# Explicit step lists for every engine, with overlapping chunks, a convolution shared by three engines, and expert pairs interleaved over the partitions

## The chip, the cores and the metric

The kernel runs on the 8 cores of one Trainium2 chip. Each core takes 4 of the 32 images; there is no exchange between cores. The metric is the device time of the slowest core in microseconds (us); here it is the median of 3 runs. One execution was also taken by the profiler.

## The reference, cut to what matters

Input `x` is 32 x 64 x 56 x 56 in float32 (images, channels, height, width).

```python
x = x + conv_ref(ln_c(x))              # attention on pooled grids
t = x as tokens (B, 56*56, 64)
t = t + moe(ln_t(t))                   # 8 experts, top 2
```

The attention part pools each normalised image to grids of 16x16 (queries) and of 11x11, 8x8, 6x6 and 4x4 (237 keys), adds to each grid a depthwise 3x3 convolution of itself, normalises over the channels, projects, attends with 8 heads of 8 channels, projects again and enlarges the 16x16 result to 56x56 bilinearly:

```python
q = pool(x, 16);  q = q + dwconv3x3(q);  q = layernorm(q) @ qw.T
p = [pool(x, n) + dwconv3x3(pool(x, n)) for n in (11, 8, 6, 4)]
k, v = layernorm(concat(p)) @ kvw.T
o = softmax(q @ k.T * HD**-0.5) @ v;  o = resize(o @ projw.T + projb)
```

The expert part, for each token:

```python
probs = softmax(tokens @ router_w.T);  rw, re = top_k(probs, 2);  rw /= rw.sum()
out = tokens
for e in range(8):
    h = gelu(tokens @ w1[e] + b1[e])               # exact gelu
    out = out + combine[:, e] * (h @ w2[e] + b2[e])
```

## The kernel before

A core holds its 4 images as 2 pairs: the 128 partitions are 2 images x 64 channels. A pair's 3136 pixels are 7 chunks of 448, a chunk 4 tiles of 112 pixels. So there are 14 chunks for each core.

Stage 1 makes the attention of both pairs. For each chunk, PE (TensorE) centres and transposes (L442, step "center"), ACT (ScalarE) squares, DVE (VectorE) sums and normalises (L829, L837), PE multiplies by a pool table (L470, "normalize"); 28 tiles accumulate all five grids of a pair in one bank. ACT copies the grids out ("evac", L652 to L661). The convolution goes tap by tap: DVE takes the 16x16, 11x11 and 8x8 grid in three instructions a tap (L785, L788), POOL (GpSimd) the two small ones (L804 to L817). Then come the statistics over channels (L480, L485, "gcen", "gvar"), projections (L492 to L520), scores (L406) with their maxima on DVE (L883), the maxima's transposition (L566, "shift"), the exponent scores (L413), `exp` on ACT (L708), the value product (L578, "pv"), the denominators' reciprocal on ACT, the division on POOL (L941) and the output projection (L593, "oproj"). Score banks and exponent banks are two each, so a score waits for the maximum two before it. `warm` steps multiply without a use for the result.

Stage 2 goes over the 14 chunks. For chunk c, PE multiplies the tokens with the first layer of two experts at a time for one image (a unit; 8 units a chunk; two float32r products, L1020), ACT applies gelu (L1124), DVE multiplies by the tokens' expert weights ("weigh", L1183), PE multiplies by the second layer (L1040) into one bank, and DVE adds the sum to the image (L1260); then it is stored (L1441). The expert weights are needed on 64 partitions of an expert each: shares of a chunk go to DRAM (L1416) and come back by eight broadcasting transfers (L1428). In the same loop the next chunks are prepared: resize (L987) and add (L1162) for chunk c+3, centring (L962), squares, routing by two maxima (L1193 to L1212), scaling (L1239), high and low parts (L1090, L1276), transposition back (L999) for c+2, shares as rows (L973, L1082, L1083) for c+1. Units use 4 banks and 4 buffers in turn.

What sets the order: stage 1 follows four lists written out by hand (`ORDER_PE`, `ORDER_ACT`, `ORDER_DVE`, `ORDER_POOL`), stage 2 one fixed body for each chunk (`stage2_pe` and its like). Every engine takes its own list in order and waits at semaphores; SP issues all transfers in order. The experts of chunk 0 begin when the PE list is at its end, behind the output projection of pair 1.

## Time and profile before

| what | value |
|---|---|
| median of 3 runs | 326.38 us (325.77 to 327.68) |
| the profiled execution's own time | 324.93 us |
| its span, slowest core | 322.7 us (cores 317.1 to 322.7) |
| mean granted clock of the cores | 0.868 to 0.888 |
| PE busy | 270.4 us (84%) |
| DVE, ACT, POOL busy | 216.0 (67%), 163.1 (51%), 109.9 us (34%) |
| moved by DMA | 37.87 MB |

The span is from the first to the last instruction of the slowest core; the execution's own time has 2.2 us more around it. Busy time of an engine is not time that it sets: where every engine is below its share, look for what ended the idle time before an instruction. PE's matmuls overlap in the records, so their starts are a better measure than their lengths.

### The profile page before, as it was taken

How to read it: one execution, taken by the hardware profiler on the slowest of the kernel's cores; microseconds unless marked ns; L12 is line 12 of the kernel's file. 1: busy time of each engine (PE TensorE's matmuls, PEld its weight loads, DVE VectorE, ACT ScalarE, POOL GpSimd, SP SyncE). 2: the span in 40 equal slices, each digit the busy share in tenths (PEclk: the TensorE clock that was granted, in tenths of full speed). 3: DMA queues.
4: the chain of work that ended last, by engine and by line, in shares of the span. 5: the costliest groups of instructions: out<-in, count | busy, mean ns of one | idle time of the engine just before them, and what ended most of it. 6: DMA issues, size and time to landing. Idle time of an engine off the chain costs nothing.

```text
span 322.7 us, 4681 instructions; the slowest of 8 cores (317.1 to 322.7 us)
## 1 busy us (share of the span) xinstructions
PE 270.4 (84%) x1440; PEld 178.7 (55%) x1440; DVE 216.0 (67%) x499; ACT 163.1 (51%) x364; POOL 109.9 (34%) x230
## 2 busy tenths in 40 slices
PE   5499958357776886869999998999999999998896
PEld 5499937244343744558556465455555554664442
DVE  0355974988246434684887978878878878788453
ACT  1345334114652237356585575575665765755642
POOL 5004961500011002564354354444353442544200
PEclk9879978555957566766999999999999999999999
DMA  7997000000000000037769669469488487595691
GB/s 172 285 323 242 6 1 0 0 0 2 0 0 2 0 1 2 0 58 180 156 154 210 139 159 223 116 151 233 96 192 187 123 211 161 121 234 122 149 237 47
DMA packets 23641, 37.87 MB, mean 117 GB/s; under 512 B 3568, under 2 KB 22864, under 8 KB 23376
## 3 DMA queue, kind: packets, MB, share of 16 engines
q1 hardware_dynamic: 23616, 37.56, 49.0%
q8 instruction: 12, 0.20, 0.3%
q14 instruction: 13, 0.11, 0.1%
HBM read 33.94 MB, written 3.61 MB: 116 GB/s over the span
## 4 chain that ended last, share of the span: by engine, by line
PE 40%; DVE 25%; ACT 12%; issue 9%; POOL 7%; DMA 5%; SPq 1%; DVEq 0%; POOLq 0%; ACTq 0%
DVE prob L1183 9%; PE ps L1040 6%; PE ps L1020 4%; PE ps L470 4%; PE ps L962 4%; DVE pick L1209 4%; PE ps L578 4%; DMA xp<-in_x 3%; PE ps L406 3%; ACT prob L708 3%; PE ps L442 2%; PE ps L593 2%; ACT ps L1124 2%; PE ps L973 2%; ACT shares L1083 2%
## 5 line engine op out<-in xcount | busy, mean ns | idle before, releaser
L1124 ACT ACTIVATE ps<-ps,b 128x448 f32<-128x448 f32 x112 | 63.2, 605 | 26.8 <-PE ps L1020 26.7
L1040 PE MATMUL ps<-prob,w 128*64 128x448 f32 x224 | 65.2, 565 | 9.1 <-DVE prob L1183 9.1
L1020 PE MATMUL ps<-us,w1h 128*128 128x448 f32 x112 | 47.0, 420 | 0.0
L1183 DVE TENSOR_TENSOR prob<-ps,early 128x448 f32<-128x448 f32 x56 | 32.7, 617 | 14.6 <-ACT ps L1124 11.5
L1020 PE MATMUL ps<-us,w1l 128*128 128x448 f32 x112 | 41.5, 371 | 0.0
L1183 DVE TENSOR_TENSOR prob<-ps,prob 128x448 f32<-128x448 f32 x56 | 32.6, 617 | 11.9 <-ACT ps L1124 8.9
L1020 PEld LDWEIGHTS ps<-us,w1h 128*128 128x128 f32 x112 | 21.3, 190 | 29.8 <-issue 19.7
L708 ACT ACTIVATE prob<-ps 119x512 f32<-119x512 f32 (+1 forms) x32 | 17.7, 594 | 33.3 <-PE ps L413 33.2
L1040 PEld LDWEIGHTS ps<-prob,w 128*64 128x64 f32 x224 | 16.3, 134 | 31.7 <-DVE prob L1183 23.3
L1276 POOL TENSOR_TENSOR uts<-sq,uts 112x512 fp32r<-112x512 f32 x14 | 17.8, 1269 | 28.4 <-ACT uts L1090 28.4
L406 PE MATMUL ps<-qk 32*128 32x238 f32 x64 | 16.0, 459 | 13.5 <-DVE negmax L883 9.3
L883 DVE TENSOR_REDUCE negmax<-ps 128x2 f32<-128x474 f32 x32 | 19.4, 646 | 7.4 <-PE ps L406 7.2
L1269 POOL TENSOR_TENSOR rstd<-varr,misc 112x8 f32<-112x8 f32 x14 | 23.1, 1648 | 1.1
L1020 PEld LDWEIGHTS ps<-us,w1l 128*128 128x128 f32 x112 | 21.4, 191 | 1.0
L406 PEld LDWEIGHTS ps<-qk 32*128 32x128 f32 x64 | 11.2, 291 | 19.2 <-issue 16.5
L829 DVE TENSOR_REDUCE ssq<-sq 112x8 f32<-112x512 f32 x14 | 9.3, 680 | 18.4 <-ACT sq L629 18.4
L442 PE MATMUL ps<-center,xp 128*112 128x128 f32 x112 | 16.8, 307 | 4.4 <-DMA xp<-in_x 4.3
L413 PE MATMUL ps<-qk 32*119 32x256 f32 (+1 forms) x64 | 13.8, 432 | 6.5 <-ACT prob L708 6.5
L1097 ACT ACTIVATE top<-top 112x8 f32<-112x8 f32 x13 | 2.7, 209 | 32.7 <-POOL top L1284 32.7
L470 PE MATMUL ps<-poolm,xn 112*128 112x168 f32 x112 | 19.2, 330 | 0.0
L470 PEld LDWEIGHTS ps<-poolm,xn 112*128 112x128 f32 x112 | 18.5, 212 | 1.0 <-issue 1.0
L442 PEld LDWEIGHTS ps<-center,xp 128*112 128x112 f32 x112 | 15.5, 206 | 5.0 <-DMA xp<-in_x 4.9
...
## 6 DMA issues: line engine op xcount, KB each, us to landing
early<-rows SPq DMA_DIRECT2D x56, 224.0 KB, 5.7
prob<-rows SPq DMA_DIRECT2D x56, 224.0 KB, 5.5
xp<-in_x SPq DMA_DIRECT2D x14, 224.0 KB, 8.9
out_x<-xp SPq DMA_DIRECT2D x14, 224.0 KB, 3.9
...
poolm<-in_k_pool SPq DMA_DIRECT2D x1, 1286.2 KB, 10.8
...
```

Source lines behind the costliest of these rows:

```text
L406: return nc.tensor.matmul(bank(P_S + n % 2, 128, NKE, 256 * g), qk[r, p, b, g, 128 * qt:128 * qt + 128], qk[r, p, b, g, NQ:NTE], start=Tru ...
L413: return nc.tensor.matmul(bank(P_E + n % 2, KEYS[kt], NQ, NQ * g), qk[r, p, b, g, at:at + KEYS[kt]], qk[r, p, b, g, 0:NQ], start=True, sto ...
L442: i = pe.matmul(bank(P_TOK[n % DEEP], TILE, 128, 128 * j), xp[:, p, at:at + TILE], center[:, 0:128], start=True, stop=True)
L470: i = pe.matmul(place.rearrange("p (a r) -> p a r", a=2)[:, :, 0:G1], xn[:, (CHUNKS * p + k) % DEEP, 128 * j:128 * j + 128], poolm[:, loc: ...
L708: act.activation(prob[0:n, b, u, a, :, :].rearrange("p g q -> p (g q)"), bank(P_E + a, n, 2 * NQ), ACT.Exp, scale=SCALE).then_inc(prob_rea ...
L883: dve.tensor_reduce(negmax[:, b, qt, :, row:row + 1], src, AX_X, ALU.max, negate=True).then_inc(max_ready, 1)
L1020: i = pe.matmul(bank(P_Z[u % 4], 128, CHUNK), w[:, 128 * e:128 * e + 128], us[:, (CHUNKS * p + k) % RING, b, :], start=(w is w1h), stop=(w ...
L1040: pe.matmul(ps[C * b:C * b + C, P_Y, 0:CHUNK], w2[:, e, :], hidc[:, u % 4, :], start=False, stop=(e == EPAIRS - 1), skip_group_check=True) ...
L1124: act.activation(z, z, ACT.Gelu, bias=b1[:, e:e + 1]).then_inc(hid_ready, 1)
L1183: dve.tensor_tensor(hidc[:, u % 4, :], bank(P_Z[u % 4], 128, CHUNK), weights[chunk % 2][:, u, :], ALU.mult).then_inc(hidc_ready, 1)
L1269: pool.tensor_tensor(rstd2[:, :], varr[:, :], misc[0:TILE, M_NEGHALF:M_NEGHALF + G], ALU.pow).then_inc(rstd2_ready, 1)
L1276: pool.tensor_tensor(uts[:, :, :, C:2 * C].rearrange("p j b c -> p (j b) c"), ut[:, :, :, :].rearrange("p j b c -> p (j b) c"), uts[:, :, ...
```

## The change

Each engine, and SP, gets one list of steps for the whole program: an entry part (`ORDER_...`) that reaches into the first chunks of stage 2, and a body (`BODY_...`) that is repeated from chunk 2 on with the chunk number added. A step stands in the body with an offset, so that one body holds steps of three or four chunks: PE multiplies units 0 and 1 of the next chunk before the last second-layer products of this one. The experts of chunk 0 begin right behind the value product of pair 1; the output projection of pair 1 is done after the first units of chunk 1. Its denominators go through DRAM (`sums_out`, `sums_in`, a reciprocal on DVE in another layout, `parts_out`, `parts_in`).

The pool table holds for each tile only the columns that the tile touches, and is already divided (2320 columns where there were 2940); its transfer stands behind the seven chunks of pair 0. The convolution of the 16x16 grid is nine scaled copies on ACT that POOL adds up; ACT makes the small grids' products of pair 0 as well, which DVE sums in one instruction; DVE keeps the 11x11 and 8x8 grids. The cast of the resize table goes from DVE to POOL. The two head groups' maxima stand in one tile, so their transposition is two products, not four. Scores and exponent scores are single steps; pair 1 has three exponent banks. The weighted units have 8 buffers instead of 4.

The two experts of a unit are interleaved over the partitions (expert 0 on even ones, expert 1 on odd ones), by the layout of `w1`, `b1` and `w2`. So one transfer spreads the weights of a unit pair over all 128 partitions: four a chunk with rows of 896 elements, where there were eight with rows of 448. The store of the shares is two transfers.

```diff
+ENTRY = 2
+ALL = PAIRS * CHUNKS
...
+HIDC = 8
...
-LARGE_POOLS, SMALL_POOLS = (0, 1, 2), (3, 4)
+MIDDLE_POOLS, SMALL_POOLS = (1, 2), (3, 4)
+SMALL_ON_ACT = (0,)
...
+BODY_PE = [
+    ("first", 1, 5), ("resize", 4), ("first", 1, 6), ("first", 1, 7), ("second", 1, 0), ("second", 1, 1),
+    ("first", 2, 0), ("back", 3), ("first", 2, 1), ("second", 1, 2), ("second", 1, 3), ("centre2", 4), ("rows", 3),
+    ("first", 2, 2), ("first", 2, 3), ("first", 2, 4), ("open", 2),
+]
...
+BODY_DVE = [
+    ("scale_tokens", 3, 1), ("top", 3, 2), ("weigh", 1, 4), ("weigh", 1, 5), ("top", 3, 3), ("top", 3, 4),
+    ("top", 3, 5), ("weigh", 1, 6), ("weigh", 1, 7), ("attention", 4), ("split_attention", 5), ("y", 1),
+    ("weigh", 2, 0), ("weigh", 2, 1), ("ssq2", 4), ("top", 4, 0), ("top", 4, 1), ("weigh", 2, 2), ("weigh", 2, 3),
+    ("scale_tokens", 4, 0),
+]
...
+        P_TOK, P_POOL, P_GEN, P_PV = (0, 7, 6), 1, 2, 2
+        P_S, P_E, P_IDLE = (4, 5), ((6, 7), (6, 7, 1)), 3
...
+            if p == 0:
+                after(pe, xn_ready, PAIRS * CHUNKS)
+                after(pe, prob_ready, 8 * b + n - 1)
+            else:
+                after(pe, prob_ready, HALVES + max(8 * b + n - 2, 0))
+                if b == 0 and n == 2:
+                    after(pe, qk1_ready, 4)
...
+                elif s[0] == "plane":
+                    tap = s[2]
+                    if tap == 0:
+                        act.wait_ge(padded_ready, p + 1)
+                        act.wait_ge(made, CONVW_MADE)
+                        conv_product(p, 0, tap, grids[:, p, 0:NQ]).then_inc(plane_ready, 1)
+                    else:
+                        turn = (TAPS - 1) * p + tap - 1
+                        after(act, plane_added, turn - 2)
+                        conv_product(p, 0, tap, planes[:, turn % 3, :]).then_inc(plane_ready, 1)
...
+                elif s[0] == "plane_sum":
+                    tap, turn = s[2], (TAPS - 1) * p + s[2] - 1
+                    after(pool, plane_ready, TAPS * p + tap + 1)
+                    if tap > 1:
+                        after(pool, plane_added, turn)
+                    total = grids[:, p, 0:NQ]
+                    pool.tensor_tensor(total, total, planes[:, turn % 3, :], ALU.add).then_inc(plane_added, 1)
...
+                elif s[0] == "resize_made":
+                    pool.wait_ge(resize_in, 16)
+                    pool.tensor_copy(resize[:, :], raw_resize).then_inc(resize_made, 1)
...
+                elif s[0] == "small_sum":
+                    turn = SMALL_ON_ACT.index(p) + 1
+                    after(dve, small_planes_ready, TAPS * turn)
+                    dve.tensor_reduce(grids[:, p, GRID_AT[3]:NTOK], small_planes[:, :, :].rearrange("p t n -> p n t"), AX_X,
+                                      ALU.add).then_inc(small_summed, 1)
...
+        def conv_product(p, i, tap, dst):
+            dst = dst.rearrange("p (h w) -> p h w", w=POOLS[i])
+            return nc.scalar.activation(dst, conv_source(p, i, tap), ACT.Identity if tap == 0 else ACT.Copy,
+                                        **({"bias": convb[:, i:i + 1]} if tap == 0 else {}), scale=convw[:, i, tap:tap + 1])
...
+        def normalise(p, b):
+            pool = nc.gpsimd
+            if p == 0:
+                after(pool, drec_ready, b + 1)
+            else:
+                after(pool, parts_in, 64)
+            after(pool, op_ready, upto(1, p, 0))
+            pool.tensor_tensor(onorm[:, b, :], osum[:, b, :], drec[:, :] if p == 0 else den[:, b, :],
+                               ALU.mult).then_inc(on_ready, 1)
...
+            after(pe, us_ready, 2 * c + b + 1)
+            if c == 0 and u == 0:
+                pe.wait_ge(made, B2_MADE)
+                after(pe, max_ready, HALVES * PAIRS)
+                after(pe, prob_ready, HALVES * PAIRS)
+                after(pe, osum_ready, 2 * PAIRS)
+            after(pe, hidc_ready, UNITS * c + u - 3)
...
+            if u % 2 == 0:
+                dve.wait_ge(weights_ready[c % 2][u // 2], 16 * (c // 2 + 1))
+            if c == 0 and u == 0:
+                dve.wait_ge(pv_ready, 4 * PAIRS)
+            after(dve, w2_done, UNITS * c + u - HIDC + 1)
+            dve.tensor_tensor(hidc[:, u % HIDC, :], bank(P_Z[u % 4], 128, CHUNK), weights[c % 2][:, u, :],
+                              ALU.mult).then_inc(hidc_ready, 1)
...
+        def repeated(steps):
+            return [(s[0], c + s[1], *s[2:]) for c in range(ENTRY, ALL + 3) for s in steps if c + s[1] < ALL]
...
+            def spread_shares(c, e):
+                slot = c % 2
+                after(sp, hidc_ready, UNITS * (c - 2) + 2 * e + 2)
+                if c == 0:
                     sp.wait_ge(proj_ready, PAIRS)
                     sp.wait_ge(vp_ready, PAIRS)
-                if chunk == 1:
+                if c == 1:
                     sp.wait_ge(pv_ready, 4 * PAIRS)
-                sp.wait_ge(stored, 16 * (chunk + 1))
-                for half in range(2):
-                    for b in range(2):
-                        for odd in range(2):
-                            first = EXPERTS * b + 4 * half + odd
-                            sp.dma_start(weights[slot][64 * odd:64 * odd + 64, 4 * half + b:4 * half + b + 3:2, :],
-                                         rows_dram[slot, first:first + 3:2, :].partition_broadcast(64)
-                                         ).then_inc(weights_ready[slot][half], 16)
-            spread_shares(0)
-            for p in range(PAIRS):
-                for k in range(CHUNKS):
-                    if p < PAIRS - 1 or k < CHUNKS - 1:
-                        spread_shares(CHUNKS * p + k + 1)
-                    sp.wait_ge(y_ready, p * CHUNKS + k + 1)
-                    at = slice(k * CHUNK, (k + 1) * CHUNK)
-                    sp.dma_start(out_dram[p, :, at], xp[:, p, at]).then_inc(out_done[k], 16)
+                sp.wait_ge(stored, 32 * (c + 1))
+                rows = rows_dram[slot].rearrange("(e o b) n -> e o (b n)", e=EPAIRS, b=2)
+                sp.dma_start(weights[slot][:, 2 * e:2 * e + 2, :].rearrange("p b n -> p (b n)"),
+                             rows[e].partition_broadcast(64)
+                             ).then_inc(weights_ready[slot][e], 16)
...
+                    elif s[0] == "sums_out":
+                        sp.wait_ge(osum_ready, 2 * PAIRS)
+                        sp.dma_start(sums_dram, osum[HD:HD + 97:32, :, :].rearrange("p b n -> p (b n)")
+                                     ).then_inc(sums_out, 16)
...
+                    elif s[0] == "parts_in":
+                        sp.wait_ge(parts_out, 16)
+                        sp.wait_ge(dlog_ready, 2)
+                        for j in range(4):
+                            sp.dma_start(den[32 * j:32 * j + 32, :, :].rearrange("p b n -> p (b n)"),
+                                         parts_dram[j, :].partition_broadcast(32)).then_inc(parts_in, 16)
```

The order of PE in stage 2 before, from one third-expert product on (names with `w1h`, `w1l` are first-layer products, `w2` second-layer ones, `share` the shares' rows):

```order
L1040 MATMUL ps<-prob,w2 64x448 x2
L987 MATMUL ps<-resize,osplit 128x448 x2
L999 MATMUL ps<-eye,uts 128x112 x8
L1040 MATMUL ps<-prob,w2 64x448 x2
L1020 MATMUL ps<-us,w1h 128x448
L1020 MATMUL ps<-us,w1l 128x448
L1020 MATMUL ps<-us,w1h 128x448
L1020 MATMUL ps<-us,w1l 128x448
L962 MATMUL ps<-center,xp 112x144 x4
L973 MATMUL ps<-eye,share 128x112 x4
```

And now:

```order
L1280 MATMUL ps<-prob,w2 64x448 x4
L1258 MATMUL ps<-us,w1h 128x448
L1258 MATMUL ps<-us,w1l 128x448
L1243 MATMUL ps<-eye,uts 128x112 x8
L1258 MATMUL ps<-us,w1h 128x448
L1258 MATMUL ps<-us,w1l 128x448
L1280 MATMUL ps<-prob,w2 64x448 x4
L1205 MATMUL ps<-center,xp 112x144 x4
L1216 MATMUL ps<-eye,share 128x112 x4
L1258 MATMUL ps<-us,w1h 128x448
L1258 MATMUL ps<-us,w1l 128x448
L1258 MATMUL ps<-us,w1h 128x448
```

Second-layer products now stand four in a row, and a unit of the next chunk stands on each side of the transposition (`eye,uts`), ahead of the last four.

The order of DVE before, around the add of the experts' sum (the second `xp<-ps,xp`; `prob<-ps,prob` and `prob<-ps,early` are weighings):

```order
L1183 TENSOR_TENSOR prob<-ps,early 128x448 x2
L1162 TENSOR_TENSOR xp<-ps,xp 128x448
L1260 TENSOR_TENSOR xp<-ps,xp 128x448
L1183 TENSOR_TENSOR prob<-ps,prob 128x448 x2
L1222 TENSOR_REDUCE ssq<-sq 112x8
L1224 COPY logit<-ps 112x64
L1183 TENSOR_TENSOR prob<-ps,prob 128x448
L1193 TENSOR_REDUCE top<-logit 112x8
L1195 TENSOR_TENSOR pick<-logit,top 112x64
L1183 TENSOR_TENSOR prob<-ps,prob 128x448
L1201 TENSOR_TENSOR pick<-pick,misc 112x64
L1203 TENSOR_REDUCE top<-pick 112x8
```

And now:

```order
L1429 TENSOR_TENSOR prob<-ps,early 128x448 x2
L1355 TENSOR_TENSOR xp<-ps,xp 128x448
L1437 TENSOR_TENSOR xp<-ps,xp 128x448
L1429 TENSOR_TENSOR prob<-ps,prob 128x448 x2
L1397 TENSOR_REDUCE ssq<-sq 112x8
L1399 COPY logit<-ps 112x64
L1367 TENSOR_REDUCE top<-logit 112x8
L1369 TENSOR_TENSOR pick<-logit,top 112x64
L1377 TENSOR_TENSOR pick<-pick,misc 112x64
L1379 TENSOR_REDUCE top<-pick 112x8
L1429 TENSOR_TENSOR prob<-ps,prob 128x448 x2
L1414 TENSOR_TENSOR sq<-ps,rstd 112x256 x2
```

The two weighings behind the add are kept; the third and fourth moved behind the first four routing steps and stand together.

The order of PE at the end of stage 1 before (`prob,val` is the value product, `wp,onorm` the output projection):

```order
L987 MATMUL ps<-resize,osplit 128x448 x2
L578 MATMUL ps<-prob,val 32x256 x16
L449 MATMUL ps<-eye 128x128 x2
L999 MATMUL ps<-eye,uts 128x112 x8
L962 MATMUL ps<-center,xp 112x144 x4
L449 MATMUL ps<-eye 128x128 x2
L973 MATMUL ps<-eye,share 128x112 x4
L987 MATMUL ps<-resize,osplit 128x448 x2
L593 MATMUL ps<-wp,onorm 128x64 x8
L999 MATMUL ps<-eye,uts 128x112 x8
L1020 MATMUL ps<-us,w1h 128x448
```

And now:

```order
L1243 MATMUL ps<-eye,uts 128x112 x8
L706 MATMUL ps<-prob,val 32x256 x8
L1205 MATMUL ps<-center,xp 112x144 x4
L1216 MATMUL ps<-eye,share 128x112 x4
L540 MATMUL ps<-qk 118x256 x4
L1231 MATMUL ps<-resize,osplit 128x448 x2
L1268 MATMUL ps<-us,stack 128x448 x2
L1271 MATMUL ps<-shares,b2s 128x448
L540 MATMUL ps<-qk 118x256 x2
L706 MATMUL ps<-prob,val 32x256 x16
L1243 MATMUL ps<-eye,uts 128x112 x8
L1258 MATMUL ps<-us,w1h 128x448
```

Between the last value product and the first `w1h` product a resize, two transpositions, a centring, the shares' rows and the output projection stood; one transposition is left, and most of the others moved ahead of the value product.

## Rows read from the trace of the kernel before

**Rows 1.** The page's head: span of the slowest core.
```profile
span 322.7 us, 4681 instructions; the slowest of 8 cores (317.1 to 322.7 us)
```
**Rows 2.** The page: granted TensorE clock in 40 equal slices, in tenths.
```profile
PEclk9879978555957566766999999999999999999999
```
**Rows 3.** Timeline of DVE, L1260: start, length (us), form [idle before, releaser].
```profile
160.53 0.62 DVE L1260 TENSOR_TENSOR xp<-ps,xp 128x448 f32<-128x448 f32 x1 [0.53 <-PE ps L1040]
...
223.74 0.62 DVE L1260 TENSOR_TENSOR xp<-ps,xp 128x448 f32<-128x448 f32 x1 [0.53 <-PE ps L1040]
236.36 0.62 DVE L1260 TENSOR_TENSOR xp<-ps,xp 128x448 f32<-128x448 f32 x1 [0.53 <-PE ps L1040]
...
299.71 0.62 DVE L1260 TENSOR_TENSOR xp<-ps,xp 128x448 f32<-128x448 f32 x1 [1.06 <-PE ps L1040]
...
319.53 0.63 DVE L1260 TENSOR_TENSOR xp<-ps,xp 128x448 f32<-128x448 f32 x1 [1.06 <-PE ps L1040]
```
**Rows 4.** One chunk's window: busy PE, PEld, DVE, ACT, POOL; clock, DMA share, GB/s.
```profile
223.00:235.61 12.61, 11.83 (x59) 7.03 (x57) 10.15 (x26) 7.94 (x18) 5.50 (x12) 1.00 0.68 148
```
**Rows 5.** Timeline of PE in that chunk.
```profile
230.49 0.47 PE L1020 MATMUL ps<-us,w1h 128*128 128x448 f32 x1
230.81 0.37 PE L1020 MATMUL ps<-us,w1l 128*128 128x448 f32 x1
231.01 0.37 PE L1020 MATMUL ps<-us,w1h 128*128 128x448 f32 x1
...
231.52 1.16 PE L1040 MATMUL ps<-prob,w 128*64 128x448 f32 x4
232.60 0.67 PE L987 MATMUL ps<-resize,osplit 128*128 128x448 f32 x2
...
234.82 1.50 PE L1040 MATMUL ps<-prob,w 128*64 128x448 f32 x4 [0.78 <-DVE prob L1183]
```
**Rows 6.** Timeline of DVE in and behind that chunk.
```profile
231.57 1.11 DVE L1209 TENSOR_TENSOR pick<-pick,top 112x64 f32<-112x64 f32 x1
...
237.60 1.16 DVE L1183 TENSOR_TENSOR prob<-ps,prob 128x448 f32<-128x448 f32 x2 [0.61 <-ACT ps L1124]
```
**Rows 7.** Timeline of PE, DVE and POOL in the first 80 us.
```profile
17.76 3.74 PE L470 MATMUL ps<-poolm,xn 112*128 112x168 f32 x16
...
45.02 1.98 PE L480 MATMUL ps<-early,center 128*128 128x493 f32 x2 [2.67 <-POOL early L817]
...
37.34 6.03 DVE L788 SCALAR_TENSOR_TENSOR early<-early,convw 128x256 f32<-128x256 f32 x18
...
59.55 1.21 DVE L883 TENSOR_REDUCE negmax<-ps 128x2 f32<-128x474 f32 x2 [0.29 <-PE ps L406]
...
77.07 2.02 DVE L847 CAST resize<-prob 128x3584 fp32r<-128x3584 f32 x1
...
33.69 1.47 POOL L810 TENSOR_TENSOR small_sum<-small_sum,small_term 128x72 f32<-128x72 f32 x1
...
36.21 0.34 POOL L810 TENSOR_TENSOR small_sum<-small_sum,small_term 128x72 f32<-128x72 f32 x1
...
44.82 0.61 POOL L756 CAST sel<-prob 128x512 fp32r<-128x512 f32 x1
```
**Rows 8.** Timeline of PE and DVE from stage 1 into stage 2.
```profile
129.65 3.57 PE L578 MATMUL ps<-prob,val 119*32 119x256 f32 x32
...
141.27 3.68 PE L593 MATMUL ps<-wp,onorm 128*128 128x64 f32 x16 [0.61 <-POOL onorm L941]
...
146.12 0.72 PE L1020 MATMUL ps<-us,w1h 128*128 128x448 f32 x1
...
148.52 1.16 DVE L1183 TENSOR_TENSOR prob<-ps,early 128x448 f32<-128x448 f32 x2 [3.11 <-DMA early<-rows]
```
**Rows 9.** The page, DMA issues: count, KB each, median us to landing.
```profile
early<-rows SPq DMA_DIRECT2D x56, 224.0 KB, 5.7
prob<-rows SPq DMA_DIRECT2D x56, 224.0 KB, 5.5
```

1065 lines of the change are left out of this document (561 added, 504 removed).

## The prediction

> **What bounds the kernel now.** I read five views, in this order. The busy shares and the span give 322.7 us on the slowest core [rows 1]; the granted clock in 40 slices [rows 2] is at its full level from the middle of the span on and lies near its half level (0.5 of full) in much of slices 12 to 20. The timeline then splits the span in two. The first expert product (L1020) starts at 146.12 [rows 8]; all before it is stage 1. The last add of a chunk's experts (L1260) starts at 160.53 for chunk 0 and at 319.53 for chunk 13 [rows 3].
>
> Stage 2 is periodic: 160.53 to 299.71 are 11 chunks, 139.18 us, so 12.65 each, two neighbours are 12.62 apart (223.74, 236.36) [rows 3]. In such a period PE is busy 11.83, DVE 10.15, ACT 7.94 and POOL 5.50 of 12.61 us, and the DMA engines 68% of it [rows 4]. No engine is full. PE's gaps are one wait of 0.78 for DVE, about 0.5 more inside the product that follows it (1.50 instead of 0.9 to 1.1, since the second operand is not weighted yet) [rows 5]; DVE waits for PE before the add (0.53) and for ACT's gelu behind it (0.61) [rows 3, 6]. The bound is the hand-over PE, ACT, DVE, PE inside one chunk, in orders that leave nothing of another chunk to do.
>
> Stage 1 is a chain of small steps with PE often at half clock. Its marks: first pooling product 17.76, the group statistics of image pair 0 (L480) 45.02 after POOL's small convolution, first maxima (L883) 59.55 [rows 7], last attention-value product (L578) of pair 1 129.65 to 133.22, output projection of pair 1 141.27 to 144.95, first experts 146.12, where DVE then waits 3.11 us for the first spread weights [rows 8].
>
> **The change, part by part, against the execution's own time, 324.93 us.**
>
> *Entry of stage 1.* The pool table falls from 2940 to 2320 columns and is loaded behind all seven chunks of pair 0. Before, the first pooling product begins at 17.76 with four centring chunks queued in front, at half clock. I take 15 for it: six chunks are now centred while the table lands. Bounds: not before 12 (a smaller table behind 0.9 MB more input), not after 18. From there to the grids PE has seven pooling steps at 8 products each; a product of 168 columns becomes one of 56 to 104, and it can't go below the weight load beside it. I count 0.9 to 1.8 a step by clock, and the grids 5 us earlier.
>
> *Convolution.* It now runs on three engines. DVE had 18 steps of 27 on the way, here 18 in 6.03 us [rows 7]; it keeps two grids of three. ACT makes the 16x16 grid's nine products and the 6x6 and 4x4 ones of pair 0, POOL only adds eight planes instead of 19 small steps. POOL's steps of pair 0 are slow: the same small add takes 1.47 at 33.69 and 0.34 at 36.21 [rows 7], slow when a DVE tap runs beside it. Eight plane additions at 0.65 (the cast of 512 elements takes 0.61) are 5.2 at best and 11 at the slow row's price. ACT's part (9 planes, 18 small ones, three squares and statistics between) I put at 9, so grids to L480 fall from 14 us to about 11, and L480 from 45.02 to 37. Bounds 34 and 42.
>
> The Trainium skill, "SBUF — State Buffer", section "Who interferes with whom", says that a VectorE instruction with two SBUF inputs blocks a GpSimd instruction that reads SBUF, and the other way round. The rows at 33.69 and 36.21 agree; by the rule the plane additions and the moved resize cast (below) would each delay DVE's taps, and L480 would be at 42, the late bound.
>
> *Attention of pair 0.* L480 to the first maxima took 14.53 (45.02 to 59.55); three pooling steps no longer stand in front of the projection: I take 13.5, so 50.5. From there DVE needed until 77.07 for 16 maxima and the other pair's taps, and a cast of 2.02 [rows 7]. The cast goes to POOL (0.61 for 512 elements, so some 4.3 for 3584, not on the path unless it meets DVE). Sixteen maxima at 0.6, nine taps at 0.5 instead of eight at 1.0 (6.03 for six of them [rows 7]), two qk copies and an addition: 16.5 us, and single scores instead of pairs keep DVE fed. The end of this part moves from 79.7 (77.07, the cast and an addition) to 67.5: 12 us early.
>
> *Attention of pair 1.* The same gain is carried; there is no second one, as PE does projection, values and scores between. But routing of chunks 0 and 1 now stands in it. Behind the last maxima DVE has two chunks of routing, some 4.6 us each (10.15 of a period less eight weightings at 0.58 at most and two adds at 0.62, [rows 3, 4, 6]), PE two centrings and a transposition, and each waits once for POOL and ACT. I put the last L578 end from 133.22 to 121.5, by 12 early.
>
> *Entry of stage 2.* Before, 12.9 us lie between the last L578 and the first L1020: centring, routing of chunk 1, POOL, projection of pair 1 (3.68 at half clock). In the new list only one transposition stands between, and the projection comes 1.5 chunks later, its denominators inverted through DRAM. I take 2 us: first L1020 at 123.5, 22.6 early. The denominators' way is four transfers behind one another, some 14 us, and there are about 20 us of expert work before the projection; if it comes late, PE stands in front of it, by at most 5 us. From first product to first add was 14.41 (146.12 to 160.53) and included the 3.11; now chunk 1's first units and three chunks' routing stand in it and I take 15.5. First add: 139.0, 21.5 early. Bounds 130 and 149: all my stage 1 steps right and no wait, or half of them lost.
>
> *The period.* Before: [rows 5] an expert product takes 0.20 in a row of its kind (230.81 to 231.01) and 0.32 when it is first (230.49 to 230.81), and about as much is lost on leaving. PE changed kinds ten times a chunk and now changes six times: 0.1 each, 0.4 off. PE without its waits is 12.61-0.78-0.5-0.4 = 10.9. DVE has 10.15 of work, of which one step of 1.11 [rows 6] that takes a quarter of that elsewhere; so 9.4 to 10.5 with gaps. The first two units of the next chunk are now multiplied before the last two second-layer products, so DVE's work behind its add is ready: the 0.61 goes. What is late next is the routing chain: transposition, two copies, centring, square, sum, four small steps and two weightings, scaling, high and low part, transposition again: about 10.6 us with 0.1 for each hand-over, since the banks are shared. Three candidates at 10.6 to 10.9 that disturb each other: I take 11.4. Bounds: 10.8, and 12.6 as before (0 gained).
>
> Ten periods of 11.4, then 11.0, 9.0 and 8.6 as centring, resize and rows fall away: 142.6 against 159.00 before: 16.4 less. In the last chunk DVE had waited for weights. A spread now is four transfers of 448 KB instead of eight of 224 KB (about 5.6 us from issue to landing [rows 9]); the bytes are the same, 68% of 12.61 = 8.6 us of a period [rows 4], and 8.6 is below 11.4. So I give it nothing of its own.
>
> Sum: 324.93 - 21.5 - 16.4 = 287.0. The median of the three runs lies 1.45 above the profiled execution; I predict 288.
>
> **Rivals.** (A) *The routing chain sets the period.* For it: its length, 10.6, is within 0.3 of PE's; POOL's low part or a wait for gelu makes it 12.2. Then 10 x 0.8 = 8 more: 296. Against: every link has other work beside it. (B) *Stage 1 gives little.* Its orders are tight, and PE at half clock makes each product twice as long: [rows 2] show 0.5 where PE is fed in pieces, and the idle warm-up products are gone. With the first L1020 at 133 instead of 123.5: 298. (C) *Better:* period 10.9 and first L1020 at 118: 288-5-5.5 = 277. (D) *Slower than before:* the spreads become the bound. A period waits for its weights if 1.8 MB take longer than it; to lose the 21.5 us and the 16.4 us, 38 in all, ten periods must be 3.8 longer, 15.2 us, and the spread's 8.6 us must become 15.2. It decides above 11.4. For it: each transfer now reads only two DRAM rows 64 times over. Against: rows are longer, 3584 bytes, and the count of pieces halves; I'd expect no loss. Time 327 or more. (E) *It doesn't do what it says:* the first experts wait in their place for pair 1's end all the same, and chunks don't overlap; then only the 12 us of stage 1 come: 314.
>
> **How the numbers follow.** The forecast 0.45; A 0.17, B 0.16, C 0.12, D 0.03, E 0.03, and 0.04 for a result within 0.5% of before or mixed worse ones. The range that holds 8 in 10 takes the forecast's own 283 to 293, A, B and most of C: 276 to 303. A measurement of this kernel tells 0.5% (1.6 us). Faster by more: all but D and half of the rest, 0.95; within: 0.02; slower: 0.03.
>
> **What would show it.** L480 near 37 and the first maxima near 50; the first expert product within 3 us of the last L578 of pair 1, near 123; its projection without a wait of PE; adds of chunks 11.4 apart, PE's busy share above 95% in a period, no DVE wait behind the add. A period at 12 with PE waiting for POOL's low part would be A; a first expert product at 133 with granted clock 0.5 before it B; DVE waits for weights in every chunk D. It is wrong if the period is above 12.2 or the first add after 149.

## The result, and the profile after

The changed kernel takes 278.46 us (median of 4 runs, 277.17 to 280.03) against 327.03 (325.77 to 333.53) on the same chip: ratio 0.853, 95% interval 0.847 to 0.859, some 48 us faster. A fourth execution of the kernel before, the 333.53, lifts its median from the 326.38 given further up. The forecast was 288 with a range of 276 to 303: the direction and the range held, the value is 9.5 us too high.

The head of the page, the busy line and the granted clock in 40 slices (a slice is 6.9 us now, 8.1 before):

```profile
span 276.7 us, 4765 instructions; the slowest of 8 cores (272.0 to 276.7 us)
...
PE 245.0 (89%) x1380; PEld 167.7 (61%) x1380; DVE 197.6 (71%) x478; ACT 169.7 (61%) x388; POOL 112.1 (41%) x228
...
PEclk9979789955597555879999999999999999999999
```

The span falls by 46.0 us from [rows 1]. The clock line is like [rows 2]: between slices 9 and 16 TensorE still runs mostly at its half level, 1.2 GHz, though that stretch is shorter.

The marks of stage 1, in the timeline of PE, POOL and DVE (start, length, engine, line, what, idle time before and its releaser). They answer to [rows 7, 8]: L604 is the pooling product (L470 before), L619 the group statistics (L480), L1091 the maxima (L883), L706 the attention-value product (L578), L1258 the first expert layer (L1020), L1280 the second (L1040).

```profile
16.84 1.92 PE L604 MATMUL ps<-poolm,xn 112*128 112x88 f32 x16
...
25.54 0.45 ACT L818 ACTIVATE early<-ps 128x128 f32<-128x128 f32 x2 [2.92 <-PE ps L604]
...
35.12 5.58 POOL L1164 TENSOR_TENSOR early<-early,planes 128x256 f32<-128x256 f32 x6 [4.17 <-ACT planes L1022]
...
118.90 3.38 PE L706 MATMUL ps<-prob,val 119*32 119x256 f32 x32 [0.69 <-ACT prob L895]
...
139.00 0.62 DVE L1437 TENSOR_TENSOR xp<-ps,xp 128x448 f32<-128x448 f32 x1 [0.85 <-PE ps L1280]
```

The last L706 ends at 122.28, one transposition (L1243) follows, and the first expert product is at 123.15. The first add (L1437) is at 139.00, exactly the forecast, which is partly luck: this is the slowest core, the other seven have it between 134.3 and 138.3 (mean of all eight 136.4).

The steady part, one chunk in the timeline of PE, then of ACT and DVE, and its window (busy PE, PEld, DVE, ACT, POOL; clock, DMA share, GB/s), beside [rows 3 to 6]:

```profile
193.01 1.23 PE L1205 MATMUL ps<-center,xp 128*112 128x144 f32 x8
...
194.91 0.36 PE L1258 MATMUL ps<-us,w1h 128*128 128x448 f32 x1
195.11 0.36 PE L1258 MATMUL ps<-us,w1l 128*128 128x448 f32 x1
...
196.74 0.57 PE L1231 MATMUL ps<-resize,osplit 128*128 128x448 f32 x2
197.43 0.44 PE L1258 MATMUL ps<-us,w1h 128*128 128x448 f32 x1
197.71 0.37 PE L1258 MATMUL ps<-us,w1l 128*128 128x448 f32 x1
197.96 0.45 PE L1258 MATMUL ps<-us,w1h 128*128 128x448 f32 x1
...
198.53 1.72 PE L1280 MATMUL ps<-prob,w 128*64 128x448 f32 x8
200.19 0.47 PE L1258 MATMUL ps<-us,w1h 128*128 128x448 f32 x1
...
203.64 0.50 PE L1205 MATMUL ps<-center,xp 128*112 128x144 f32 x2
...
194.28 0.60 ACT L1292 ACTIVATE sq<-ps 112x512 f32<-112x512 f32 x1 [1.49 <-PE ps L1205]
...
193.15 0.62 DVE L1437 TENSOR_TENSOR xp<-ps,xp 128x448 f32<-128x448 f32 x1 [0.84 <-PE ps L1280]
...
194.91 0.69 DVE L1397 TENSOR_REDUCE ssq<-sq 112x8 f32<-112x512 f32 x1
...
196.67 1.15 DVE L1429 TENSOR_TENSOR prob<-ps,early 128x448 f32<-128x448 f32 x2
...
203.78 0.62 DVE L1437 TENSOR_TENSOR xp<-ps,xp 128x448 f32<-128x448 f32 x1 [0.84 <-PE ps L1280]
...
193.15:203.78 10.63, 10.51 (x58) 6.73 (x59) 9.41 (x26) 7.89 (x17) 5.50 (x14) 1.00 0.58 193
```

The period is 10.63 where it was 12.62. PE is busy 10.51 of it and shows no wait, but its starts show one: the expert products of a row follow each other at 0.20 (194.91, 195.11), while the resize of two products (196.74) takes 0.69 to the next start, and three products behind it 0.28, 0.25 and 0.28. The products at 197.43 and 197.96, of units 6 and 7, each begin 0.14 after DVE ends a weighting (196.67, x2: ends at 197.29 and 197.82); they write into the banks that these weightings read. DVE shows one wait, 0.84 in front of the add, and none for gelu behind it. Its sum of squares (L1397) begins 0.03 after the square on ACT ends (194.28 + 0.60).

So one loop passes through three engines, counted from the start of a centring: 1.27 to the square, 1.90 to its sum, 4.81 to the end of the weighting of unit 3, 4.95 to the product of unit 7 on PE, and 5.68 of products more to the next centring, 10.63 together. The experiments below are read against this loop.

From the first add to the last at 273.58 are 134.6 us, 159.0 before: stage 2 gives 24.4 us and stage 1 with the entry 21.5.

The chain that ends the kernel passes through the spread weights of the last chunk (start, length, what):

```profile
261.77 5.41 DMA prob<-rows
267.18 0.04 DVEq L486
```

### The profile page after: what moved, and what is told of

Read it like the earlier page. It is cut to its first block, busy times and chain, and to the rows that moved or that the text cites. A ratio compares the mean times of both kernels' runs of the same rounds, so it can differ in the third digit from the quotient of the medians.

```text
span 276.7 us, 4765 instructions; the slowest of 8 cores (272.0 to 276.7 us)
## 1 busy us (share of the span) xinstructions
PE 245.0 (89%) x1380; PEld 167.7 (61%) x1380; DVE 197.6 (71%) x478; ACT 169.7 (61%) x388; POOL 112.1 (41%) x228
## 4 chain that ended last, share of the span: by engine, by line
PE 64%; DVE 14%; ACT 8%; issue 5%; POOL 4%; DMA 4%; SPq 0%; POOLq 0%; DVEq 0%; ACTq 0%
PE ps L1280 15%; PE ps L1258 14%; PE ps L1205 6%; PE ps L706 4%; PE ps L1243 4%; DVE negmax L1091 3%; PE ps L1231 3%; PE ps L579 3%; DVE early L980 3%; PE ps L604 3%; PE ps L533 2%; DMA prob<-rows 2%; DMA misc<-in_k_misc 2%; PE ps L770 2%; POOL early L1164 2%
## 5 line engine op out<-in xcount | busy, mean ns | idle before, releaser
L1280 PE MATMUL ps<-prob,w 128*64 128x448 f32 x224 | 48.8, 553 | 0.0
L1258 PE MATMUL ps<-us,w1h 128*128 128x448 f32 x112 | 46.6, 416 | 1.6 <-DVE prob L1429 1.3
L1258 PE MATMUL ps<-us,w1l 128*128 128x448 f32 x112 | 40.9, 365 | 0.0
L1258 PEld LDWEIGHTS ps<-us,w1h 128*128 128x128 f32 x112 | 21.0, 188 | 21.8 <-issue 20.2
L1429 DVE TENSOR_TENSOR prob<-ps,early 128x448 f32<-128x448 f32 x56 | 32.0, 615 | 1.6 <-ACT ps L1336 1.5
L579 PE MATMUL ps<-center,xp 128*112 128x128 f32 x112 | 20.8, 353 | 11.5 <-DVE xn L1043 6.8
L1453 POOL TENSOR_TENSOR uts<-sq,uts 112x512 fp32r<-112x512 f32 x14 | 17.9, 1277 | 24.2 <-ACT uts L1309 24.2
L895 ACT ACTIVATE prob<-ps 119x512 f32<-119x512 f32 (+1 forms) x32 | 17.8, 596 | 14.2 <-PE ps L540 14.1
L579 PEld LDWEIGHTS ps<-center,xp 128*112 128x112 f32 x112 | 18.6, 242 | 12.9 <-issue 8.0
L1280 PEld LDWEIGHTS ps<-prob,w 128*64 128x64 f32 x224 | 13.9, 135 | 20.4 <-issue 14.1
L1091 DVE TENSOR_REDUCE negmax<-ps 128x2 f32<-128x474 f32 x32 | 19.5, 643 | 6.1 <-PE ps L533 5.9
L1258 PEld LDWEIGHTS ps<-us,w1l 128*128 128x128 f32 x112 | 21.2, 189 | 0.7
L533 PE MATMUL ps<-qk 32*128 32x238 f32 x64 | 16.9, 418 | 4.5 <-DVE negmax L1091 3.8
L1205 PEld LDWEIGHTS ps<-center,xp 128*112 128x112 f32 x112 | 15.0, 185 | 8.8 <-DVE xp L1355 6.3
L1292 ACT ACTIVATE sq<-ps 112x512 f32<-112x512 f32 x14 | 8.4, 597 | 18.6 <-PE ps L1205 18.6
L1205 PE MATMUL ps<-center,xp 128*112 128x144 f32 x112 | 18.1, 307 | 1.1 <-ACT us L1329 1.1
L1437 DVE TENSOR_TENSOR xp<-ps,xp 128x448 f32<-128x448 f32 x14 | 8.7, 624 | 12.8 <-PE ps L1280 12.8
L533 PEld LDWEIGHTS ps<-qk 32*128 32x128 f32 x64 | 11.9, 264 | 9.1 <-issue 7.1
```

What stands on the lines that cost most here:

```text
L533: return nc.tensor.matmul(bank(score_bank(p, b, n), 128, NKE, 256 * g), qk[r, p, b, g, 128 * qt:128 * qt + 128], qk[r, p, b, g, NQ:NTE], s ...
L579: i = pe.matmul(bank(P_TOK[n % DEEP], TILE, 128, 128 * j), xp[:, p, at:at + TILE], center[:, 0:128], start=True, stop=True)
L895: act.activation(prob[0:n, b, u, a, :, :].rearrange("p g q -> p (g q)"), bank(exp_bank(p, b, m), n, 2 * NQ), ACT.Exp, scale=SCALE).then_in ...
L1091: dve.tensor_reduce(negmax[:, b, qt, row:row + 2], src, AX_X, ALU.max, negate=True).then_inc(max_ready, 1)
L1205: i = pe.matmul(bank((P_FA, P_FB)[j // 2], TILE, 144, 144 * (j % 2)), xp[:, p, at:at + TILE], center[:, :], start=True, stop=True)
L1258: i = pe.matmul(bank(P_Z[u % 4], 128, CHUNK), w[:, 128 * e:128 * e + 128], us[:, c % RING, b, :], start=(w is w1h), stop=(w is w1l))
```

## The experiments

Two theories for the period stood against each other. *P*: PE's own row of products is the period. *D* or *R*: DVE's list with its one hand-over, or the routing chain that runs through all engines, is. Unless said, each kernel is the changed one with one edit; the first time is the median of its runs; "period" is the distance of two adds in the steady part.

**Eight products fewer on PE.**

```
-            for w in (w1h, w1l):
+            for w in (w1h,):
```

> The changed kernel with the low-part product of the first layer left out (eight products of 128x448 fewer in each chunk; the hidden units are less exact, all else is the same). Theory P, TensorE's own work is the period of 10.64 us: a product in a row takes 0.20, so a chunk has 1.64 us less on PE; the next bound is DVE, 10.63 less its one wait of 0.84, that is 9.8. Period 9.8 to 9.9, time 278.5 - 13 x 0.8 = 268 (266 to 270), PE waits appear before the second-layer products. Theory R, the routing chain of about 10.6 us is as long as PE's work: period stays at 10.5 or above, time 276 to 278.

Measured: 276.74 us, period 10.37. PE lost 1.6 us of work and the period only 0.27. Rows of PE, ACT and DVE:

```profile
198.71 0.47 PE L1258 MATMUL ps<-us,w1h 128*128 128x448 f32 x1
...
201.14 0.53 ACT L1329 ACTIVATE us<-ps 128x448 fp32r<-128x448 f32 x1
...
202.10 1.23 PE L1205 MATMUL ps<-center,xp 128*112 128x144 f32 x8
202.21 0.62 DVE L1437 TENSOR_TENSOR xp<-ps,xp 128x448 f32<-128x448 f32 x1 [0.53 <-PE ps L1280]
```

P falls: PE has idle time now (up to 0.57 in front of unit 6, for DVE's weightings) and the period does not go to 9.8. The loop stays. Its part before unit 7 is as long as it was (1.90 from the centring to the sum of squares), and its part behind loses only 0.27: three low products of 0.20 are gone there, but single products follow each other less closely, and the transposition now waits for POOL's low part (L1453). The time is in R's range, the period 0.13 under R's 10.5. The second tokens copy (L1329) is done at 201.67 and holds nothing, as the centring follows the last second-layer product at 202.10.

**One VectorE step more** (0.62 us, its result unused).

```
+            if u == 2:
+                dve.tensor_tensor(spare[:, :], bank(P_Z[u % 4], 128, CHUNK), weights[c % 2][:, u, :], ALU.mult)
```

> The changed kernel with one more VectorE multiplication of 128x448 (0.61 us) in each chunk, beside the third weighting, its result unused. Theory P, PE's work is the period and DVE has 0.84 us of idle time in front of the add of a chunk: the wait shrinks to about 0.2, period 10.64 to 10.75, time 278.5 to 280. Theory D, DVE's order with its hand-overs is the bound, and the 0.84 only shows where it is handed over: period 11.2, time 278.5 + 13 x 0.6 = 286.

Measured: 283.96 us, period 11.17, +0.54, and the wait in front of the add is unchanged:

```profile
205.28 0.62 DVE L1440 TENSOR_TENSOR xp<-ps,xp 128x448 f32<-128x448 f32 x1 [0.83 <-PE ps L1281]
...
208.81 0.61 DVE L1431 TENSOR_TENSOR spare<-ps,prob 128x448 f32<-128x448 f32 x1
209.34 1.15 DVE L1432 TENSOR_TENSOR prob<-ps,prob 128x448 f32<-128x448 f32 x2
...
210.10 0.45 PE L1259 MATMUL ps<-us,w1h 128*128 128x448 f32 x1 [0.27 <-DVE prob L1432]
```

D's number. The 0.84 is no slack: it is the way from DVE's last weighting over PE's last second-layer products back to the add. The added step moves the next one by 0.53 (208.81 to 209.34; DVE's steps of this size follow each other at 0.53 although each lasts 0.62), and the period grows by the same 0.54. It stands in front of the weightings of units 2 and 3, inside the loop, and none of it was hidden: the loop is the whole period. The profile's chain of releases goes the same way in this run: centring (205.21), square, sum of squares, routing steps, the added step, weightings, the products of units 6 and 7 (210.10), and all of PE's products up to the next centring (216.39).

**One VectorE step shorter.** From chunk 1 on one weighting covers 64 of 448 columns.

```
+            n = 64 if u == 2 and c > 0 else CHUNK
```

> The changed kernel where, from chunk 1 on, one of the eight weightings of a chunk is made over 64 of its 448 columns (its other columns keep the previous chunk's values), about 0.4 to 0.5 us less on DVE. Theory D (DVE's list, 9.8 us of work without a gap, and one hand-over of 0.84 behind its last weighting are the period): period 10.15 to 10.25, time 278.5 - 5 to 6 = 273. Theory P (PE's own work is at 10.5 or more): period not below 10.5, time 277 or more, and DVE's wait in front of the add grows from 0.84 to 1.2.

Measured: 278.30 us, period 10.54. DVE does 0.41 less (0.21 instead of 0.62) and the period falls by 0.10. DVE's wait in front of the add stays at 0.84; a new one appears behind the short step:

```profile
197.33 0.21 DVE L1430 TENSOR_TENSOR prob<-ps,early 128x64 f32<-128x64 f32 x1
197.76 0.62 DVE L1430 TENSOR_TENSOR prob<-ps,early 128x448 f32<-128x448 f32 x1 [0.22 <-ACT ps L1336]
...
198.53 0.44 PE L1258 MATMUL ps<-us,w1h 128*128 128x448 f32 x1 [0.16 <-DVE prob L1430]
```

The weighting of unit 3 now waits for ACT, which makes the gelu of that unit behind the square, two copies of the shares and the gelu of unit 2, and PE's product of unit 7 waits for the weighting. The loop goes over ACT instead of DVE and is 0.1 shorter. So 10.54 is not PE's own work, though P's period and time came (its longer wait in front of the add did not). PE's own work can be read from two kinds of chunk. Every seventh chunk resizes with four products instead of two (0.81 instead of 0.41), and there PE's row has no wait and is 10.56 long (204.21 to 214.77 in this run). An ordinary chunk has 0.4 less: some 10.15, an estimate from these rows.

**DVE works in the gap.**

```
-("attention", 4), ("split_attention", 5), ("y", 1), ("weigh", 2, 0), ("weigh", 2, 1),
+("attention", 4), ("split_attention", 5), ("weigh", 2, 0), ("y", 1), ("weigh", 2, 1),
```

> The changed kernel with one step of the repeated part of DVE's list moved: the first weighting of the next chunk stands in front of the add instead of behind it, so that DVE works while PE ends the last second-layer product. Theory D: the 0.84 wait falls by the 0.53 of that step, period 10.1 to 10.2 if PE's own work is below that, time 273 to 275. Theory P: period stays at 10.5 to 10.64, time 277 to 278.5. If the step waits for its gelu there, period 10.6 or above.

Measured: 277.87 us, period 10.64. The gap is filled and comes back elsewhere:

```profile
204.03 0.63 DVE L1437 TENSOR_TENSOR xp<-ps,xp 128x448 f32<-128x448 f32 x1
...
205.79 0.69 DVE L1397 TENSOR_REDUCE ssq<-sq 112x8 f32<-112x512 f32 x1 [0.60 <-ACT sq L1292]
...
213.75 0.61 DVE L1429 TENSOR_TENSOR prob<-ps,early 128x448 f32<-128x448 f32 x1
214.67 0.62 DVE L1437 TENSOR_TENSOR xp<-ps,xp 128x448 f32<-128x448 f32 x1 [0.31 <-PE ps L1280]
```

P's number, but not its reason. The moved weighting is outside the loop: the sum of squares (L1397) waits for ACT's square whether DVE is free or not, 1.90 after the centring as before, and the period is the loop's 10.64.

**The price of changing kinds on PE.** The second-layer products in four places instead of two; three changes of kind more in a chunk.

```
-("resize", 4), ("first", 1, 6), ("first", 1, 7), ("second", 1, 0), ("second", 1, 1),
-("first", 2, 0), ("back", 3), ("first", 2, 1), ("second", 1, 2), ("second", 1, 3),
+("resize", 4), ("second", 1, 0), ("first", 1, 6), ("first", 1, 7), ("second", 1, 1),
+("first", 2, 0), ("second", 1, 2), ("back", 3), ("first", 2, 1), ("second", 1, 3),
```

> The changed kernel with the same products, but in the repeated part of PE's list the second-layer products stand in four places between other products instead of two, which makes three more runs of products of one kind in a chunk. Theory P with the cost of a change of kinds: entering a run of another kind takes 0.30 instead of 0.20, and leaving costs about as much; three more runs are six more edges of 0.05 to 0.1, so 0.3 to 0.6 more in each of ten periods: period 10.95 to 11.2, time 281.5 to 284. Rival: the edges are hidden by weight loads and waits, period 10.64, time 278.5.

Measured: 286.48 us, period 11.33, more than expected.

```profile
207.26 1.23 PE L1205 MATMUL ps<-center,xp 128*112 128x144 f32 x8
208.82 0.60 PE L1216 MATMUL ps<-eye,share 112*128 112x112 f32 x4 [0.33 <-POOL share L1491]
...
212.41 0.97 PE L1280 MATMUL ps<-prob,w 128*64 128x448 f32 x4
213.31 0.47 PE L1258 MATMUL ps<-us,w1h 128*128 128x448 f32 x1
213.62 0.37 PE L1258 MATMUL ps<-us,w1l 128*128 128x448 f32 x1
```

Here PE's row and one wait are the period. From the centring to the shares' rows are 1.56 instead of 1.07, since the shares on POOL come late: 0.49. What is left, 10.84, is 0.69 more than the 10.15 of PE's row in an ordinary chunk, for three changes: 0.23 each. Its parts are in the rows: four second-layer products take 0.90 by themselves where eight take 1.65, so a second run costs 0.15, and the first-layer product behind it follows at 0.31 instead of 0.20.

**One change of kinds less**, on top of the filled gap.

```
-("first", 2, 0), ("back", 3), ("first", 2, 1), ("second", 1, 2),
+("first", 2, 0), ("first", 2, 1), ("back", 3), ("second", 1, 2),
```

> The changed kernel with the first weighting of the next chunk in front of the add in DVE's repeated list (as in the run before, where the period stayed at 10.64), and in PE's repeated list both first units of the next chunk in a row and the eight transpositions behind them instead of between them: one change of kinds less in a chunk. Theory P, TensorE's own row of products is the period and an edge costs 0.08 to 0.1 on each side: period 10.45 to 10.55, time 276 to 277.5. Rival R, the routing chain (10.37 in the run without the low product) is lengthened by the 0.5 us that the transpositions come later: period 10.64 to 10.9, time 278.5 to 281.

Measured: 278.43 us, period 10.61 to 10.73, at the lower edge of rival R's numbers. The change of kinds saved is worth 0.02 in this place: from the product of unit 7 to the next centring are 5.66 instead of 5.68, as the eight transpositions take 0.86 in front of a second-layer product where they took 0.70. In an ordinary chunk the loop is 10.62. The 10.73 is the chunk with the four-product resize: the centring takes 1.24 to the next product instead of 1.07 in every chunk here, and this one has no wait of PE that absorbs it. With PE's row at 10.15 and DVE's list at 9.8 (10.63 without the wait), what an order could still gain here lies in the loop: up to 0.5 a chunk, an estimate that no run tested.

**The run-ahead undone, PE's list alone.**

```
-("second", 1, 1), ("first", 2, 0), ("back", 3), ("first", 2, 1), ("second", 1, 2), ("second", 1, 3), ("centre2", 4),
+("second", 1, 1), ("back", 3), ("second", 1, 2), ("second", 1, 3), ("first", 2, 0), ("first", 2, 1), ("centre2", 4),
```

> The changed kernel where, in the repeated part of PE's list, the first two units of the next chunk stand behind the last two second-layer products again, as in the kernel before. Theory H, the run-ahead is what lifted the old hand-over bound: DVE waits for gelu behind its add again (0.6 in the kernel before), and PE waits for the weightings before the second-layer products (0.78 plus 0.5 inside the product there); period 11.3 to 11.9, time 286 to 291. Theory K, the gain is the fewer changes between kinds of product and the overlap of routing, not these two units: PE even changes kinds once less here, period 10.5 to 10.7, time 277 to 279.

Measured: 305.18 us, period 13.4 to 14.1 in the steady part of the slowest core, outside both. The rows say where (PE, ACT):

```profile
199.00 0.37 PE L1258 MATMUL ps<-us,w1l 128*128 128x448 f32 x1
201.08 2.01 PE L1205 MATMUL ps<-center,xp 128*112 128x144 f32 x8 [1.72 <-ACT us L1329]
...
199.00 0.61 ACT L1336 ACTIVATE ps<-ps,b 128x448 f32<-128x448 f32 x1 [3.93 <-PE ps L1258]
199.54 0.54 ACT L1329 ACTIVATE us<-ps 128x448 fp32r<-128x448 f32 x1
```

ACT's list still has that unit's gelu in front of the tokens copies, so the whole routing chain waits for two expert products. On this core PE then centres at a granted clock of 0.58 (201 to 203 us; 2.01 instead of 1.23).

**The same with ACT's gelu behind the tokens too.**

```
-("gelu", 2, 7), ("gelu", 3, 0), ("tokens", 4, 0), ("tanh", 4), ("pair", 4), ("tokens", 4, 1), ("gelu", 3, 1),
+("gelu", 2, 7), ("tokens", 4, 0), ("tanh", 4), ("pair", 4), ("tokens", 4, 1), ("gelu", 3, 0), ("gelu", 3, 1),
```

> The changed kernel with the first two units of the next chunk behind the last two second-layer products in PE's repeated list, and ScalarE's first gelu of that chunk behind its tokens copies too, so that the tokens no longer wait for those units. Theory L (the 13.9 us period of the run with PE's list alone came from ScalarE's list, where that gelu stood in front of the tokens): period back to 11.2 to 11.8, time 285 to 292. Theory H2 (the units themselves are what PE and DVE lack): period 13 or more, time above 300.

Measured: 284.46 us (expected 285 to 292), period 11.19. Theory L holds: the run-ahead itself is worth 0.55 a chunk, the rest of the run before was one list out of step with another.

**The merged transfers undone.**

```
-                sp.dma_start(weights[slot][:, 2 * e:2 * e + 2, :]...
+                for b in range(2):
+                    sp.dma_start(weights[slot][:, 2 * e + b, :],
+                                 rows[e][:, CHUNK * b:CHUNK * (b + 1)].partition_broadcast(64)
```

> The changed kernel with each spreading transfer (448 KB, two rows over 128 partitions) cut into two of 224 KB, one for each image of the pair: eight issues a chunk as in the kernel before, same bytes. Theory N, the spreads are hidden in the steady part: the periods stay at 10.64 and the time at 278 to 280; the last chunks, where the queue has no slack, lose up to 1 us. Theory S, the merging is part of the gain: SyncE issues 5.2 us instead of 2.4 and the last weights of a chunk land later, DVE waits for them in the first or the last chunks: 281 to 284.

Measured: 280.93 us, ratio to before 0.861 (0.858 to 0.864), the changed kernel's 0.853 (0.847 to 0.859): 2.5 us slower, with intervals that touch, and between the two expected ranges. On the slowest core the periods stay at 10.64 and the last chunks at 9.51 and 7.01, so theory N holds there. The difference is between the adds of chunk 0 and 1. In the changed kernel they are 11.60 to 11.62 apart on all eight cores. Here three cores have the same, four have 11.9 to 12.8, and the slowest 16.89. Its rows:

```profile
139.55 2.50 POOL L759 TENSOR_TENSOR onorm<-osum,den 128x512 f32<-128x512 f32 x2 [3.79 <-DMA den<-parts_rows]
...
142.19 3.14 PE L770 MATMUL ps<-wp,onorm 128*128 128x64 f32 x16 [1.85 <-POOL onorm L759]
```

and those of the changed kernel:

```profile
138.94 2.54 POOL L759 TENSOR_TENSOR onorm<-osum,den 128x512 f32<-128x512 f32 x2 [0.59 <-DMA den<-parts_rows]
...
143.11 1.89 PE L770 MATMUL ps<-wp,onorm 128*128 128x64 f32 x16
```

Pair 1's denominators share the queue with the spreads of chunk 1. Issued at 131.43 behind four transfers they reach POOL 8.1 us later; in the changed kernel, issued at 132.39 behind two, 6.5. Where they come late PE stands in front of the projection, and on this core its granted clock is then 0.59 and 0.55 (142 to 150 us; 1.00 in the changed kernel). On all eight cores POOL waits longer for them: 1.5 to 3.8 instead of 0.3 to 1.2. The time is that of the slowest core, so the merging buys a margin there. How much of the 2.5 us it is stays open: late denominators stretch this distance with merged transfers as well (13.67 on one core of the run with eight products fewer, 12.68 on one of the run with idle products).

**The first experts held back** until those denominators have landed.

```
-("sums_in", 1), ("store", 1), ("parts_out", 1), ("spread", 1, 0), ("spread", 1, 1), ("parts_in", 1), ("store", 2),
+("sums_in", 1), ("parts_out", 1), ("parts_in", 1), ("store", 1), ("spread", 1, 0), ("spread", 1, 1), ("store", 2),
...
                 after(pe, osum_ready, 2 * PAIRS)
+                after(pe, parts_in, 64)
```

> The changed kernel where TensorE holds the first expert product until the denominators of image pair 1 have come back through DRAM; SyncE issues those four transfers ahead of the spreads of chunk 1 and DVE inverts them earlier, else nothing is moved. Theory E, the overlap of the entry hides this way: sums out and in, inversion, parts out and in take about 13 to 15 us behind the last attention-value product, so the first expert product comes at 136 to 138 instead of 123.15; the routing of chunks 1 and 2 goes on meanwhile, so the first add is 10 to 12 us later (149 to 151), time 288 to 291. Rival F, routing and spreads are what the entry waits for anyway: first add at most 4 us later, 282.

Measured: 295.02 us, first add 155.54, 16.5 us later.

```profile
136.08 0.71 PE L1259 MATMUL ps<-us,w1h 128*128 128x448 f32 x1 [13.71 <-DMA den<-parts_rows]
```

The way of the denominators is 14 us, as expected, and all of it was hidden; the routing did not go on meanwhile, since chunk 2's centring is queued behind the first expert product on PE, and the granted clock was 0.50 from 136 to 140 us. Both make the loss larger than theory E's 10 to 12; their shares are not separated.

**The plane additions nearly left out.**

```
-   pool.tensor_tensor(total, total, planes[:, turn % 3, :], ALU.add)
+   pool.tensor_tensor(total[:, 0:16], total[:, 0:16], planes[:, turn % 3, 0:16], ALU.add)
```

> The changed kernel with GpSimd's eight additions of convolution planes for each image pair made over 16 of 256 columns (the 16x16 grid is incomplete). In the changed kernel six of them take 5.58 us from 35.12 on and VectorE's taps beside them take 0.50 each. Theory S, the two engines slow each other where both read SBUF: with the additions nearly gone the taps take 0.25, ScalarE's last plane (38.8) no longer waits for a free plane buffer, and the group statistics of pair 0 (40.95) start 1.5 to 2.5 us earlier; time 1.5 to 3.5 us less, 275 to 277. Rival A, ScalarE's products are the end of the convolution: the statistics at most 0.7 us earlier and the time within 0.8 us of 278.5.

Measured: 276.84 us. L619 of pair 0 starts at 39.2 in the mean of the eight cores instead of 39.8, that of pair 1 at 65.0 instead of 67.8, and the first add comes at 134.3 instead of 136.4. The same two taps beside the short additions (second row) and, in the changed kernel, beside the full ones (third):

```profile
40.61 1.06 PE L619 MATMUL ps<-early,center 128*128 128x493 f32 x2 [0.87 <-DVE early L1071]
...
35.90 0.56 DVE L980 SCALAR_TENSOR_TENSOR early<-early,convw 128x121 f32<-128x121 f32 x2
```

```profile
35.28 0.99 DVE L980 SCALAR_TENSOR_TENSOR early<-early,convw 128x121 f32<-128x121 f32 x2
```

The taps slow down as in theory S (0.28 and 0.50), and the time is in its range, but L619 of pair 0 gains 0.6, rival A's size, since the sum over the small planes on DVE (L1071, first row) is now the last before the statistics. Most comes with pair 1. The run also takes away POOL's own additions, so some 2 us is the most that the two engines' slowing of each other can cost here.

**Idle products back in stage 1**, fifteen steps of two each (the expectation below miscounts them as thirteen).

```
+    ("warm", 0, 0), ("center", 0, 0), ("center", 0, 1), ("warm", 0, 0), ("warm", 0, 0), ("center", 0, 2), ("warm", 0, 0),
...
```

> The changed kernel with the idle products of 128x128 put back between the steps of stage 1 on TensorE, thirteen places with two each. Theory W, they kept the clock up: the granted clock of the first 45 us rises above its 0.5 to 0.8, the pooling steps take less and the group statistics start 1 us or more earlier, time 276.5 to 277.5. Rival O, they only take PE time where a real step waits (26 products of 0.1 to 0.2 us), the clock in slices 11 to 16, where the attention sets it, stays: time 278 to 280.

Measured: 279.42 us, first add 138.89 (mean of the cores 136.4, as in the changed kernel). The clock line reads

```profile
PEclk9999689855687557699999999999999999999999
```

A few early slices are higher, the attention's are not, and the time is the same within its spread: leaving them out cost nothing, putting them back gains nothing.

## Why the prediction was right, and where not

**Stage 1 and entry, forecast first add 139.0, measured 139.00.** The sum held, its terms less well. The first pooling product came at 16.8 instead of 15, L619 at 40.95 instead of 37 (inside 34 to 42), first maxima at 52.3 instead of 50.5, the addition behind pair 0's maxima ended at 71.2 instead of 67.5; each two to four microseconds late. Pair 1 gave that back: its last L706 ended at 122.28 (121.5), the first expert product came at 123.15 (123.5). "The same gain is carried; there is no second one" was the step that missed: from the addition's end to the end of the last L706 are 51.1 us, where before 79.7 to 133.2 were 53.5, and no run here isolates where these 2.4 us came from. That two errors cancel, and the slowest core's place within the cores' spread of 4.7, make the 139.0 luck. The parts of stage 1 (smaller pool table, shared convolution, third exponent bank) were not taken back one by one either.

**The SBUF rule.** By the rule the prediction had L619 at 42; it came at 40.95. In this case's rows a tap costs 0.50 beside a full plane addition and 0.28 beside a short one, and the six additions average 0.93 where one at 30.32 took 0.64. The Trainium skill, "SBUF — State Buffer", section "Who interferes with whom", calls the shared ports an exclusive lock between VectorE with two SBUF inputs and GpSimd; the slowing of both sides agrees. Its price was at most 0.6 us on pair 0's path and 2 us at the first add, not the 5 between 37 and 42.

**Entry.** PE was to stand in front of the projection "by at most 5 us" if the denominators come late. It did not stand, though POOL waited 0.59 for them. The held-back run prices the overlap at 16.5 us, more than the 12.9 that the prediction read between L578 and L1020.

**The period, the step that missed.** The forecast took 11.4; measured 10.63. Two terms were off. PE's own row was put at 10.9 and is some 10.15: the prediction took 0.1 for each of four fewer changes of kind, and with the second-layer products in four places a change cost 0.23, which makes 0.5 of the 0.7. And 0.5 was added for three candidates "that disturb each other". They do not. PE's row is 10.15, DVE's list 9.8, and the period is the third candidate alone, a loop through PE, ACT and DVE of 10.63. Adding 0.53 to it cost 0.54, moving a step outside it cost nothing. The prediction had the length of its routing chain right, "about 10.6", but partly by luck: its list runs over the low part on POOL and the tokens' copies. The low part ends at 200.48, 0.2 before the transposition at 200.70 that needs it, and the last copy 0.7 before the centring (202.92, 203.64). What closes the loop is a bank: PE's product of unit 7 has to wait until the weighting of unit 3 has read it. The ten periods take 107.4 us instead of 114.0. "The 0.61 goes" was right.

**The last chunks** were forecast at 11.0, 9.0, 8.6 and came as 10.63, 9.51, 7.03: 1.4 us less in all. So stage 2 took 134.6 us instead of 142.6, which is 8.0 of the 9.5; the rest is mainly the 1.45 that the prediction added for the median of the runs, which this time lies 0.1 below the profiled execution. (The prediction's 287.0 and 1.45 make 288.5, not 288, and its routing of a chunk on DVE, 10.15 less 4.64 and 1.24, is 4.3 and not 4.6; neither changes the account.)

**Transfers, given "nothing of its own".** Right in the steady part, where the DMA share is 0.58 of the period (0.68 before) and the split changed nothing. At the entry up to 2.5 us may hang on it, through the denominators' transfers. The prediction had named their being late as a risk, not as something that the merging bears on. The Trainium skill, "DMA: Bandwidth & Descriptors", section "Rules for kernel authors", advises against cutting a transfer over disjoint partition halves. The kernel before did that, 224 KB to 64 partitions each, with 5.5 to 5.7 us from issue to landing; 224 KB over all 128 partitions, as in the split run, took 4.1 to 4.2, and 448 KB 5.5. The direction agrees, but the loads beside them differ.

**Rivals.** C (277: period 10.9, first expert product at 118) came closest in time, with its period even too long and its entry too early. A named the right kind of mechanism, a chain through all engines that sets the period, but put it at 12.2; it is 10.63. B, D and E did not come: the first expert product stood behind the last L706 without waiting for pair 1's denominators, and no steady weighting waited for its weights.
